# Row sums of x by accumulating DMA one graph ahead, and turns of adj and squares of the output in other steps

### What does this kernel compute?

```python
scores = x.mean(axis=1) @ router_w + router_b
top1 = jnp.argmax(scores, axis=-1)
W = expert_w[top1]
support = jnp.einsum('bnh,bhk->bnk', x, W)
out = jnp.einsum('bnm,bmk->bnk', adj, support)
s = jax.ops.segment_sum(out.sum(axis=1), top1, num_segments=n_exp)
ss = jax.ops.segment_sum((out * out).sum(axis=1), top1, num_segments=n_exp)
...
y = (out - m) * inv * bn_gamma[top1][:, None, :] + bn_beta[top1][:, None, :]
x = _layernorm(x + relu(y))
```

### Which lines change?

The row sums of x no longer come from GpSimd additions. For graph b + 1 GpSimd issues eight DMAs of 512 KB during graph b, the first a plain copy of rows of x into a quarter of out that is free then, the other seven accumulating onto it, each after the one before has landed. For graph 0 there are two such chains of four, joined by one addition on VectorE (the `isinstance` branch, taken for graph 0 alone). `share_out` and `choose` for graph b + 1 run in steps 7 and 8 of graph b, and the score matmul inside step 9. The eight turns of the next adj move from steps 5 to 12 into steps 8 to 12, as 1, 2, 2, 2, 1. The squares of out move from four each in steps 12 and 13 to two in step 13 and two in each of steps 0 to 2 of the next graph. At the start the x loads of graph 0 go to ScalarE's queue, and the router's tables to SyncE's; the batch norm's tables are loaded and turned near the end of the graphs.

```diff
-        p_scores = acc[1][0:1, HC - 1, 0:SCORES]
-        p_gb = acc[1][:, 0, 0:GB]
+
+        p_first_scores = acc[1][0:1, HC - 1, 0:SCORES]
+        p_scores = acc[0][0:1, HC - 1, 0:SCORES]
+        p_gb = acc[0][:, 0, 0:GB]
         p_choice = acc[0][:, HC - 1, 0:B]
...
-        xs = quarter(zT, 0, 1)
+        xs = quarter(out, 0, 1)
...
-                        if n == 2:
-                            sp.wait_ge(x_added, b * 6 + 6)
...
                     load_experts(b)
-                    for c in (2, 3, 4):
-                        load_next_adj(b, c)
                     load_next_x(b, 0, 3)
+                    load_next_adj(b, 2)
+                    load_next_x(b, 2, 4)
+                    load_next_adj(b, 3)
+                    load_next_adj(b, 4)
+                    load_next_x(b, 3, 5)
                     load_next_adj(b, 5)
-                    load_next_x(b, 2, 4)
                     load_next_adj(b, 6)
-                    load_next_x(b, 3, 5)
+                    load_next_x(b, 1, 6)
...
-                with pool.Fori(0, B) as b:
-                    pool.wait_ge(l_in[0], l_landed(b, 0))
-                    pool.wait_ge(l_in[1], l_landed(b, 0))
-                    for u in range(2):
-                        pool.tensor_tensor(part(xs, u), part(L11, u), part(L12, u), ALU.add).then_inc(x_added, 1)
-                    pool.wait_ge(x_added, b * 6 + 2)
-                    pool.tensor_tensor(part(xs, 0), part(xs, 0), part(xs, 1), ALU.add).then_inc(x_added, 1)
-                    pool.wait_ge(x_added, b * 6 + 3)
-                    pool.tensor_tensor(xs[:, 0, :], xs[:, 0, :], xs[:, 1, :], ALU.add).then_inc(x_added, 1)
-                    pool.wait_ge(combined, combined_after(b, 0, 4))
-                    pool.wait_ge(x_added, b * 6 + 4)
-                    pool.tensor_tensor(xs[:, 1:3, :], part(L21, 0), part(L21, 1), ALU.add).then_inc(x_added, 1)
-                    pool.wait_ge(x_added, b * 6 + 5)
-                    pool.tensor_tensor(xs[:, 1, :], xs[:, 1, :], xs[:, 2, :], ALU.add).then_inc(x_added, 1)
-
+                def sum_rows(b, c, into, landed):
+
+                    if landed is not None:
+                        pool.wait_ge(x_summed, landed)
+                        pool.sem_inc(carried, 1)
+                        pool.dma_start(into, x_rows[b, c], accum_op=ALU.add).then_inc(x_summed, 16)
+                    else:
+                        pool.dma_start(into, x_rows[b, c]).then_inc(x_summed, 16)
+
+
+                pool.wait_ge(l_in[0], 64)
+                for c in range(C):
+                    sum_rows(0, c, xs[:, 2 * (c % 2):2 * (c % 2) + 2, :], c // 2 * 32 if c > 1 else None)
+                with pool.Fori(0, B - 1) as b:
+                    pool.wait_ge(shares_ready, b + 1)
+                    pool.wait_ge(out_stored[1], b * 16 + 16)
+                    pool.wait_ge(squared, b * C + 1)
+                    pool.sem_inc(carried, 1)
+                    for c in range(C):
+                        sum_rows(b + 1, c, xs[:, 0:2, :], b * 128 + (128 + 16 * c) if c else None)
...
+                def score(b, run, of, place):
+
+                    def between(s, u):
                         if (s, u) == (2, 1):
-                            pe.wait_ge(shares_ready, b + 1)
-                            pe.wait_ge(dve_evac, dve_evac_after(b, 0, 1))
-                            pe.matmul(p_scores, ones[:, 0:1], shares[:], start=True, stop=True).then_inc(scored, 1)
+                            pe.wait_ge(shares_ready, of + 1)
+                            pe.wait_ge(dve_evac, dve_evac_after(b, run, 1))
+                            pe.matmul(place, ones[:, 0:1], shares[:], start=True, stop=True).then_inc(scored, 1)
                         if (s, u) == (3, 0):
-                            pe.wait_ge(scores_read, b + 1)
-
-                    def spread_choice(s, u):
-                        if spread and (s, u) == (2, 1):
-                            pe.wait_ge(choice_noted, B + 1)
-                            pe.wait_ge(dve_evac, dve_evac_after(b, 1, 1))
-                            pe.matmul(p_choice, ones[0:1, :], choice[:], start=True, stop=True).then_inc(choice_spread, 1)
-                        if spread and (s, u) == (3, 0):
-                            pe.wait_ge(bn_steps, 2)
-
-                    run_of(b, 0, score)
-                    run_of(b, 1, spread_choice)
-
-                pe.wait_ge(bn_steps, 1)
+                            pe.wait_ge(scores_read, of + 1)
+                    return between
...
+                run_of(0, 0, score(0, 0, 0, p_first_scores))
                 with pe.Fori(0, B - 1) as b:
-                    graph(b, False)
-                graph(B - 1, True)
+                    run_of(b, 1, score(b, 1, b + 1, p_scores))
+                    run_of(b + 1, 0, no_more)
+                run_of(B - 1, 1, spread_choice)
...
-                def take_squares(b, half):
-                    for n in range(HC):
-                        c = half * HC + n
-                        act.wait_ge(squared, b * C + ((1 - half) * HC + n + 1))
-                        act.sem_inc(carried, 1)
-                        act.activation(junk[:], out[:, c, :], ACT.Square,
-                                       accum_out=sums_of(b, c, 2)).then_inc(squared, 1)
-
-                def step(b, j, more, store):
+                def square(b, n):
+
+                    act.wait_ge(squared, b * C + (n + 1))
+                    act.sem_inc(carried, 1)
+                    c = (n + HC) % C
+                    act.activation(junk[:], out[:, c, :], ACT.Square, accum_out=sums_of(b, c, 2)).then_inc(squared, 1)
+
+                def store(b, half):
+                    for j2 in range(2):
+                        n = 2 * half + j2
+                        act.dma_start(outT_blocks[b, half, j2], quarter(out, half, j2)).then_inc(out_stored[n], 16)
+
+                def step(b, j):
+
                     evacuate(b, j)
-                    if more or j + 2 < ALL:
-                        prepare(b, j + 2, 1)
-                    if more or j + 3 < ALL:
-                        prepare(b, j + 3, 0)
+                    prepare(b, j + 2, 1)
+                    if j == ALL - 1:
+                        act.wait_ge(dve_evac, dve_evac_after(b, 1, 3))
+                        square(b, 0)
+                    elif j < 3 and not isinstance(b, int):
+                        square(b - 1, 2 * j + 2)
+                    prepare(b, j + 3, 0)
                     if j == STEPS + 5:
                         act.wait_ge(dve_evac, dve_evac_after(b, 1, 3))
-                        if store:
-                            for j2 in (1, 0):
-                                act.dma_start(outT_blocks[b, 1, j2], quarter(out, 1, j2)).then_inc(out_stored[2 + j2], 16)
-                        take_squares(b, 1)
-                    if j == STEPS + 6:
+                        store(b, 1)
+                    if j == ALL - 1:
+                        square(b, 1)
                         act.wait_ge(act_evac, act_evac_after(b, 1, 5))
-                        if store:
-                            for j2 in (0, 1):
-                                act.dma_start(outT_blocks[b, 0, j2], quarter(out, 0, j2)).then_inc(out_stored[j2], 16)
-                        take_squares(b, 0)
+                        store(b, 0)
+                    elif j < 3 and not isinstance(b, int):
+                        square(b - 1, 2 * j + 3)
 
                 for j, u in ((0, 0), (0, 1), (1, 0), (1, 1), (2, 0)):
...
-                    dve.wait_ge(x_added, b * 6 + 6)
+                    dve.wait_ge(x_summed, b * 128 + 128)
+                    if isinstance(b, int):
+                        dve.tensor_tensor(two, two, free, ALU.add).then_inc(x_sums_joined, 1)
+                        dve.wait_ge(x_sums_joined, 1)
...
+                TURNS_BEFORE = (0, 1, 3, 5, 7)
+
+                def step(b, j):
+
                     if j % STEPS in (1, 5):
                         add_product(b, j)
-                    if more or j + 2 < ALL:
-                        prepare(b, j + 2, 1)
+                    prepare(b, j + 2, 1)
+                    if STEPS < j < STEPS + 6:
+                        turn_next(b, TURNS_BEFORE[j - STEPS - 1])
                     if j % STEPS == 4:
                         add_c22(b, j // STEPS)
-                    if more or j + 3 < ALL:
-                        prepare(b, j + 3, 0)
-                    if j == 0:
-                        share_out(b)
-                    if j == 1:
-                        choose(b)
-                    if more and 5 <= j < 5 + C:
-                        turn_next(b, j - 5)
+                    prepare(b, j + 3, 0)
+                    if STEPS + 1 < j < STEPS + 5:
+                        turn_next(b, TURNS_BEFORE[j - STEPS - 1] + 1)
+                    if j == STEPS:
+                        share_out(b + 1)
+                    if j == STEPS + 1:
```

(183 more changed lines are left out.)

### What does the profiler show before the change?

The page is one execution under the profiler, slowest core; times in us unless marked ns, Lnnn a source line. Parts: engine busy times, 40 slices in busy tenths (PEclk is TensorE's granted clock), DMA queues, the critical chain, the costliest instruction groups (busy, mean ns, idle before and its releaser), DMA issues.

```text
span 3215.0 us, 36458 instructions
## 1 busy us (share of the span) xinstructions
PE 2710.1 (84%) x11811; PEld 2250.3 (70%) x11811; DVE 2553.9 (79%) x2740; ACT 1669.1 (52%) x1809; POOL 302.4 (9%) x138
## 2 busy tenths in 40 slices
PE   4999999898989898989898989899999988443432
PEld 3877778787878787878787878787777876343332
DVE  6787878787878787888888887878787875786675
ACT  2454545445545445455545454545454544786665
POOL 1020202020101001020202020202020200000000
PEclk9999999999999999999999999999999999676666
DMA  6252514242424242433333332425151433799998
GB/s 119 66 144 65 144 59 130 79 124 85 117 85 122 87 98 98 101 108 91 104 88 110 87 108 83 125 72 137 65 144 65 124 111 149 276 415 413 413 413 324
DMA packets 245339, 461.85 MB, mean 144 GB/s; under 512 B 19970, under 2 KB 85570, under 8 KB 245314
## 3 DMA queue, kind: packets, MB, share of 16 engines
q1 hardware_dynamic: 192480, 331.41, 34.3%
q10 hardware_dynamic: 52834, 130.13, 10.5%
HBM read 331.45 MB, written 130.02 MB: 144 GB/s over the span
## 4 chain that ended last, share of the span: by engine, by line
PE 53%; issue 22%; DVE 18%; ACT 3%; POOL 1%; SPq 1%; ACTq 1%; DMA 0%; DVEq 0%; POOLq 0%
PE acc L346 53%; DVE t_lo L621 4%; DVE l L588 3%; DVE s_lo L618 2%; DVE adjT L588 2%; DVE out L627 2%; ACT s_hi L445 1%; DVE zT L640 1%; POOL ln_scale L324 1%; DVE adjT L572 1%; DVE zT L656 1%; DVE t_sum L588 1%; DVE quadrant_sums L659 1%; SPq L204 1%; ACT junk L491 0%
## 5 line engine op out<-in xcount | busy, mean ns | idle before, releaser
L346 PE MATMUL acc<-t_hi,s_hi 128*128 128x512 f32 x3584 | 1432.4, 400 | 97.9 <-ACT zT L484 64.2
L346 PE MATMUL acc<-t_lo,s_hi 128*128 128x512 f32 x3584 | 1425.9, 398 | 0.0
L346 PE MATMUL acc<-t_hi,s_lo 128*128 128x512 f32 x3584 | 1422.5, 397 | 0.0
L346 PEld LDWEIGHTS acc<-t_hi,s_hi 128*128 128x128 f32 x3584 | 692.8, 193 | 251.0 <-issue 66.1
L618 DVE TENSOR_TENSOR s_lo<-l,s_hi 128x1024 fp32r<-128x1024 f32 x384 | 484.1, 1261 | 447.4 <-ACT s_hi L445 447.4
L346 PEld LDWEIGHTS acc<-t_hi,s_lo 128*128 128x128 f32 x3584 | 691.3, 193 | 147.2
L346 PEld LDWEIGHTS acc<-t_lo,s_hi 128*128 128x128 f32 x3584 | 692.0, 193 | 144.3
L445 ACT ACTIVATE s_hi<-l 128x1024 fp32r<-128x1024 f32 x384 | 404.4, 1053 | 372.1 <-PE acc L346 361.0
L400 PE MATMUL acc<-ident,out_u 128*128 128x128 f32 x960 | 173.8, 366 | 262.2 <-ACT out_u L526 262.2
L400 PEld LDWEIGHTS acc<-ident,out_u 128*128 128x128 f32 x960 | 166.8, 198 | 269.2 <-issue 269.2
L621 DVE TENSOR_TENSOR t_lo<-adjT,t_hi 128x1024 fp32r<-128x1024 f32 x192 | 300.0, 1563 | 0.0
(11 more groups left out here) (88 smaller groups left out, 1844.9 us busy)
## 6 DMA issues: line engine op xcount, KB each, us to landing
l<-in_x SPq DMA_DIRECT2D x256, 256.0 KB, 4.8
l<-in_L_gnn_expert_w SPq DMA_DIRECT2D x64, 1024.0 KB, 5.0
adj_raw<-in_adj SPq DMA_DIRECT2D x488, 128.0 KB, 2.8
outT_scratch<-out ACTq DMA_DIRECT2D x60, 1024.0 KB, 5.4
out_u<-outT_scratch SPq DMA_DIRECT2D x30, 2048.0 KB, 24.3
x_u<-in_x SPq DMA_DIRECT2D x30, 2048.0 KB, 30.9
out_y<-x_u ACTq DMA_DIRECT2D x30, 2048.0 KB, 14.0
x_last<-in_x SPq DMA_DIRECT2D x2, 2048.0 KB, 12.1
```

The source lines that it names most:

```text
L346: last = pe.matmul(acc[bank_set][:, i, :], st[q][:, t, rows], mv[q][:, t, :], start=(first and t == 0 and n == 0), stop=(close and t == 1 ...
```

### How fast was the old version?

| what | value |
|---|---|
| median of 3 runs | 3218.35 us (3216.1 to 3218.57) |
| the profiled execution: time, span | 3216.82 us, 3215.0 us |
| matmuls of the 16 graphs (L346), first and last start | 26.1 us, 2716.8 us |
| busy: TensorE, VectorE, ScalarE, GpSimd | 84%, 79%, 52%, 9% |
| DVE L621 t_lo<-adjT, mean of one | 1563 ns |
| DVE L621 t_lo<-zT, mean of one (same shape) | 1220 ns |
| granted clock, 414.9 to 420 us, and 420 to 431 us | 0.54, 1.00 |
| DMA l<-in_x, 256 KB, issue to landing | 4.8 us |
| DMA l<-in_L_gnn_expert_w, 1024 KB, issue to landing | 5.0 us |
| DMA engines' busy share, 80 to 2540 us | 0.35 |

### What was predicted before the run?

TensorE was taken to set the pace in the first 2,700 us; 14.5 us regained less 5 for a new wait gave 9.5 us a graph, 142 over 15 graphs, start zero: 3,076 us, range 3,025 to 3,150.

### Did it help?

Run time went down by 4.1%.

| | before | after |
|---|---|---|
| median | 3218.36 us (4 runs) | 3086.4 us (4 runs, 3086.11 to 3087.43) |
| ratio to before, 95% interval | | 0.9592 (0.9575 to 0.9609) |
| profiled span | 3215.0 us | 3084.6 us |
| one graph in the loop, from the chain of waits | 166.8 us | 324.65 - 166.88 = 157.8 us |
| first long run of TensorE begins (chain) | 81.5 us | 86.8 us |

The change takes 132 us off, 4.1%. The two traces account for it: from the first long run of TensorE to the end of its last piece there are 2714.04 - 81.53 = 2632.5 us before and 2583.58 - 86.78 = 2496.8 us after, 135.7 less, or 9.05 for each of 15 graphs; the start gives 5.3 us back, and the stretch behind the graphs is the same.

The account below looks back on a forecast made before the run.

Parts of the forecast that it names:

- the start of graph 0: Start of the kernel: left at zero, less GpSimd work being set against 4 MB more to load.
- a list of three: Run 0, behind both old waits: GpSimd's additions stretch VectorE, the router sits ahead of the zT addition, eight squares hold ScalarE.
- TensorE sets the pace at 10.9 us a step: First 2,700 us: TensorE is the limit; the 14 Strassen steps of a graph need 152.3 us.
- a graph loses 14.5 us in two waits and the low clock behind them: Run 0: 5.9 us waiting for the zT addition, 4.3 for ScalarE to empty the first product, 4.3 for the clock.
- 4.3 us put on the clock: Behind the old waits in run 0: the rest of the lost time, with granted clock 0.54 after such a wait.
- A new wait of 3.3 us a graph, with 1.5 us of low clock: Run 1: score matmul waits for router (3.5 us) and additions into out (2.4), costing 5 us with low clock.
- 9.5 us won in each of 15 graphs, 142 us: Net gain in the graphs: 14.5 us of old losses less 5 for the new wait, times 15.
- Turns of adj fit into steps 8 to 12: Run 1: more turns in steps 9 to 11 fit into VectorE's waits there.
- The chain of eight accumulating DMAs is the strongest danger: Row-sum links have 7.5 us each; at 10 us VectorE stands 20 us longer a graph, about 3,375 us in all.

### Why was the prediction right?

The prediction was 3,076 us, the measurement 3086.4 us. The waits and the new wait came as forecast; the start of graph 0 was mis-sized, and the cause of the old waits was put down as a list of three where the parts depend on each other. Point by point:

- **TensorE sets the pace at 10.9 us a step, and a graph loses 14.5 us in two waits and the low clock behind them.** This held. With the change the score matmul no longer waits for the zT addition (5.9 us in the graph that the prediction read, 5.3 in the mean) nor TensorE 4.3 us for ScalarE's emptying of the first product, and the graph takes 157.8 us where it took 166.8. Of the 4.3 us put on the clock, the granted clock accounts for about 3.8 by an estimate: 0.75 over the 6.0 us from 403 us, and 0.54 over the 5.1 us from 414.9.
- **A new wait of 3.3 us a graph, with 1.5 us of low clock.** The trace shows 3.4 us, and 157.8 - 152.3 - 3.4 = 2.1 us besides. Of these about 1.4 are the low clock, by an estimate from a granted clock of 0.73 over the 5.1 us behind the wait, and the other 0.7 were not traced. With the router's VectorE operations cut to a sixteenth the changed kernel took 3042.0 us and the wait was 1.0 us, so the router, standing ahead of the additions into out, makes 2.4 of the 3.4 us.
- **9.5 us won in each of 15 graphs, 142 us.** It was 9.05, or 135.7 us.
- **Nothing for the start of graph 0.** This is the term that was mis-sized: TensorE's first long run begins 5.3 us later (86.8 us against 81.5). In the chain of waits the load that everything hangs on landed at 43.0 us before, a block of x, and at 49.2 us after, a block of adj. The loads of the six adj blocks that have tiles of their own at the start took 19.1 us to land, the median, where they took 10.6 before; more is loaded at once there (the row sums of graph 0 from 11.3 us on, and x on a second queue), and which of these delays them was not separated.
- **Turns of adj fit into steps 8 to 12.** They do. TensorE's only wait there, in step 9, is for the additions into out, and VectorE does its first turn behind them.
- **The chain of eight accumulating DMAs is the strongest danger.** It did not come true: a link took 6.5 us in the mean and not 10. In graph 1 the chain began at 261.4 us, its last link was issued at 307.2, and the router began at 319.9. With 5.5 us to landing, the median, there are about 7 us to spare.

The main cause of the 132 us is an overload of VectorE in one stretch of each graph, at the start of run 0, made of two things that the change takes out: the stretching of its operations by GpSimd's additions (1563 ns a split of adj against 1221), and the router (3.5 us just ahead of the zT addition). With both out and the squares left in their old steps the kernel took 3087.2 us, the whole gain. The parts do not add up, and this the prediction did not see, as it listed the squares as a third cause of the same rank. In the table "small" stands for GpSimd's additions cut to 16 of their 512 columns, "none" for the changed kernel without them, and the steps are those in which the squares are taken:

| GpSimd's additions | router | squares | us |
|---|---|---|---|
| full | run 0 | steps 12, 13 | 3217 |
| small | run 0 | steps 12, 13 | 3111.8 |
| full | run 1 | steps 12, 13 | 3171.1 |
| full | run 1 | spread | 3121.1 |
| none | run 1 | steps 12, 13 | 3087.2 |
| none | run 1 | spread | 3086.4 |

Taking GpSimd's additions away is worth 105 us when done first (3217 to 3111.8), 84 with the router already in run 1 (3171.1 to 3087.2), and only 35 with the squares spread too (3121.1 to 3086.4). The router's move is worth 46 us beside the additions (3217 to 3171.1) and 25 without them (3111.8 to 3087.2). So the stretching is the larger of the two. Spreading the squares is worth 50 us with VectorE late (3171.1 to 3121.1) and 0.8 with VectorE on time (3087.2 to 3086.4). ScalarE does its work in order: where it waited 9.74 us for VectorE's sum, four squares later the first product was emptied too late, and TensorE waited 3.4 us a graph for it; where it waited 3.75 us, the same four squares ahead of the emptying held nobody up. The first two rows of the table compute the router's sums in SBUF and have no row-sum DMAs, and the other four also have the turns of adj in steps 8 to 12 and the new order of loads, so the values of the router's move hold these as well. Left open is what spreading the squares alone, with router and additions in their old places, would bring, and what the turns and the order of loads bring by themselves: neither was tried.

### What carries over to other kernels?

When an engine that works in order runs late in one stretch, look for all that makes it late and for what stands behind it on the other engines. The value of each measure depends on the others that are in place. So add each alone to the kernel before, and take each alone out of the kernel after, before crediting one. Work of an engine that is wanted by no one soon (here the router of the next graph) can move into a stretch where the engine waits, but it still costs time, here 2.4 us a graph of its 3.5, if it stands just ahead of something that TensorE waits for. A short check of the start of the kernel belongs in the sum as well: here, with transfers added there, the first loads landed later.

### What did the runs show of the hardware?

- GpSimd's tensor_tensor from SBUF delayed only some of VectorE's operations. With both inputs in SBUF they took up to 3.4 us where they take 1.22 alone; a turn of adj, which has one input, took 1.23 us beside it. The Trainium skill, page "SBUF — State Buffer", section "Who interferes with whom", says that a VectorE instruction with two SBUF inputs contends with a GpSimd instruction that reads SBUF, and that one with at most one SBUF input, outside the two-port performance modes, does not; the 3.4 and 1.23 us here agree.
- Issuing an accumulating DMA of 512 KB kept GpSimd busy for 1.05 us and a plain one for 0.76. A VectorE operation with two SBUF inputs beside such an issue stayed at 1.22 us, the one at 307.36 us beside the issue at 307.16.
- A link of the chain took about 6.2 us from issue to issue (6.0 to 6.4 from 423 to 460 us); single ones took longer, as the 10.0 us from 278.8 to 288.8. Per byte the queue of the row-sum DMAs (111 accumulating, 17 plain) held the DMA engines longer than SyncE's queue of loads: 12.3% of the span for 67.12 MB against 36.2% for 327.31 MB, 1.66 times as long.
- After a wait of 3.4 us TensorE ran at a granted clock of 0.73 over the next 5.1 us, a mean of its levels of 1.2 and 2.4 GHz, then at 1.00. So this wait cost about 5.1 x (1 - 0.73) = 1.4 us more than its own length, an estimate.
